# Waiting for the loaded weights in four groups, where each is needed, instead of once for all

**Profile.** How to read it: one execution, slowest core, us unless ns; L and a number is a source line. 1 busy time by engine, 2 the same in 40 slices (tenths; PEclk the granted TensorE clock), 3 DMA queues, 4 the chain that set the end, 5 groups by cost and what they waited for, 6 DMA issues and landing times.

```text
span 2307.0 us, 59821 instructions
## 1 busy us (share of the span) xinstructions
PE 2096.2 (91%) x18784; PEld 1689.4 (73%) x18784; DVE 1693.8 (73%) x5146; ACT 1263.8 (55%) x3342; POOL 1222.3 (53%) x1810
## 2 busy tenths in 40 slices
PE   4799899899887599999999999999999999999997
PEld 3688888888876377777777777777767777777775
DVE  3698898898985367676767676767777777777774
ACT  3565565565543255555656555556555555555552
POOL 1555645645645345455555545555566565655552
PEclk9999999999999799999999999999999999999999
DMA  3000000000003200000000000000000000000000
GB/s 101 1 6 6 10 5 6 10 5 6 10 6 126 84 2 1 0 0 0 0 0 0 0 0 0 0 1 11 10 14 9 14 9 14 9 9 14 9 14 10
DMA packets 33478, 30.64 MB, mean 13 GB/s; under 512 B 10382, under 2 KB 32228, under 8 KB 33380
## 3 DMA queue, kind: packets, MB, share of 16 engines
q1 hardware_dynamic: 33380, 29.32, 4.0%
HBM read 20.92 MB, written 8.39 MB: 13 GB/s over the span
## 4 chain that ended last, share of the span: by engine, by line
PE 49%; ACT 5%; issue 5%; DVE 4%; POOL 2%; DVEq 1%; ACTq 0%; POOLq 0%
PE f_H L1305 12%; PE f_H L1317 8%; PE f_F L1186 6%; PE f_F L1187 6%; ACT L1595 3%; PE f_O L1248 3%; PE f_T L1234 3%; PE f_O L1262 3%; PE f_F L1196 2%; PE f_S L1221 2%; ACT f_E L1595 2%; PE f_H L1308 1%; PE f_H L1292 1%; POOL f_rstd L1720 1%; DVE f_E L1417 1%
## 5 line engine op out<-in xcount | busy, mean ns | idle before, releaser
L1403 DVE CUSTOM_DVE_ANT_0 f_masked<-r_mask,f_S 128x192 f32<-128x192 f32 x512 | 154.8, 349 | 151.7 <-PE f_S L1221 151.7
L1595 ACT ACTIVATE f_E<-f_masked,f_nmax 128x192 f32<-128x192 f32 x512 | 227.9, 446 | 25.4 <-DVE f_nmax L1403 17.8
L1417 DVE TENSOR_SCALAR f_E<-f_E,f_rsum 128x192 f32<-128x192 f32 x512 | 213.0, 457 | 9.1
L1672 POOL TENSOR_TENSOR f_rn<-f_rf,r_nhalf 128x8 f32<-128x8 f32 x128 | 214.0, 1672 | 10.7
L1711 POOL COPY f_V<-f_V 128x512 f32<-128x512 f32 x64 | 39.3, 615 | 299.2 <-PE f_O L1262 299.2
L1678 POOL TENSOR_TENSOR f_rot<-f_rc,f_rs 128x512 f32<-128x512 f32 x128 | 162.9, 1273 | 50.9 <-DVE f_rs L1389 50.9
L1424 DVE COPY f_ET<-f_T 128x384 f32<-128x384 f32 x256 | 140.7, 550 | 56.4 <-PE f_T L1234 53.4
L1305 PEld LDWEIGHTS f_H<-f_zT,f_w 128*128 128x128 f32 x1280 | 156.6, 194 | 33.2 <-DVE f_zT L1463 16.1
L1305 PEld LDWEIGHTS f_H<-f_zT,r_w 128*128 128x128 f32 x1280 | 154.9, 192 | 30.8 <-issue 15.3
L1554 ACT ACTIVATE f_sq<-f_F 128x512 f32<-128x512 f32 x128 | 76.5, 597 | 175.0 <-PE f_F L1187 175.0
L552 DVE SCALAR_TENSOR_TENSOR a_conv<-a_pre,a_cw,a_conv 128x256 f32<-128x256 f32 x288 | 150.6, 580 | 17.6 <-ACT a_prem L700 17.6
(11 more groups left out here) (236 smaller groups left out, 6073.4 us busy)
## 6 DMA issues: line engine op xcount, KB each, us to landing
x_norm<-r_X SPq DMA_DIRECT2D x32, 128.0 KB, 1.7
f_xn<-x_norm SPq DMA_DIRECT2D x32, 128.0 KB, 2.1
out_dram<-f_y SPq DMA_DIRECT2D x32, 128.0 KB, 1.7
r_X<-in_x_dram SPq DMA_DIRECT2D x2, 1792.0 KB, 11.5
r_rope<-in_rope_dram SPq DMA_DIRECT2D x1, 2048.0 KB
r_wqkv<-in_wqkv_dram SPq DMA_DIRECT2D x1, 1536.0 KB
f_wqkv<-in_wqkv_dram SPq DMA_DIRECT2D x1, 1536.0 KB
r_w<-in_w_dram SPq DMA_DIRECT2D x1, 1364.0 KB
```

The costliest lines, as they stand in the source:

```text
L1403: low = dve.tensor_tensor_reduce(masked[g % 2][:, j, :], mask[:, window, j, :], S[j][:, (g % 2) * BAND:(g % 2 + 1) * BAND], 1.0, 3e38, ALU ...
L1417: share = dve.tensor_scalar(E[g % 2][:, j, :], E[g % 2][:, j, :], rsum[:, h:h + 1], None, ALU.mult)
L1595: e = act.activation(E[g % 2][:, j, :], masked[g % 2][:, j, :], ACT.Exp, scale=-1.0, bias=nmax[:, h:h + 1], accum_out=psum_e[:, h:h + 1])
L1672: pool.tensor_tensor(rn[:, part, :], rf[:, part, :], nhalf[:, 0:FH], ALU.pow).then_inc(rn_ready.sem, 1)
```

**Old kernel.**

| what | value |
|---|---|
| measured time, median of 3 runs | 2309.82 us (2308.35 to 2310.03) |
| the profiled execution's own time | 2308.79 us |
| its span | 2307.0 us |
| TensorE busy | 2096.2 us, 91% |
| VectorE busy | 1693.8 us, 73% |
| ScalarE busy | 1263.8 us, 55% |
| GpSimd busy | 1222.3 us, 53% |

**Computes.**

```python
q = silu(short_conv(x @ Wq, conv_q))          # conv of 4 taps along the sequence
k = silu(short_conv(x @ Wk, conv_k))
v = silu(short_conv(x @ Wv, conv_v))
mix_inp = silu(short_conv(x @ Wmix, conv_mix))
q, k = silu(q), silu(k)
beta, gamma = sigmoid(x @ Wb), sigmoid(x @ Wdec)
o_d, S = delta_rule_chunkwise(q, k, v, beta)  # 4 heads of 64
ema_out = ema_rule(v, gamma)
mix = sigmoid(mix_inp + mix_bias)
o = rms_norm((1 - mix) * o_d + mix * ema_out, rms_w)
x = layernorm(x + o @ Wo)
x = layernorm(x + ffn(x))                     # 2 layers: local attention, gated MLP
```

**Modification.** The loads are counted on four semaphores: the early rows of x (`early_loaded`), Wq, Wk and Wv (`wide_loaded`), Wdec, Wb and Wmix (`narrow_loaded`), and the nine others (`weights`). Each engine waits for a group at its first use. VectorE clears its tiles ahead of any load, and folds in another order. Wo is loaded behind the small ones, right ahead of the tables. ScalarE runs one small Tanh at its start.

```diff
+        spare = sb("spare", [P, 1])
...
         cmix = fb("cmix", [AH, CK])
         mbias = fb("mbias", [AH, 1])
...
         weights, folded, gathered, zeroed, stored = (sem(x) for x in ("weights", "folded", "gathered", "zeroed", "stored"))
...
+        early_loaded, wide_loaded, narrow_loaded = fsem("early_loaded"), fsem("wide_loaded"), fsem("narrow_loaded")
...
-        N_WEIGHTS = 15 + B
+        N_WEIGHTS = 8 + 1
...
         @block.tensor
         def _(pe):
...
-            pe.wait_ge(folded, 5)
-            pe.wait_ge(zeroed, N_ZEROED)
...
             def turn(bank, full, freed, tiles):
                 pe.wait_ge(*freed)
...
                 for b in range(B):
                     pe.wait_ge(*xT_ready(w, b))
                     pe.wait_ge(*bank_for_projections(fb_read, fbm_read, w, b))
+                    if w == 0 and b == 0:
+                        pe.wait_ge(wide_loaded, 16 * 3)
                     for f in range(4):
...
                     pe.wait_ge(*bank_for_projections(fc_read, fcm_read, w, 2 * b))
+                    if w == 0 and b == 0:
+                        pe.wait_ge(folded, 3)
                     for f in range(4):
...
             def averages(w, g):
+                if w == 0:
+                    pe.wait_ge(folded, 5)
+                    pe.wait_ge(zeroed, N_ZEROED)
...
             def products(w, g):
...
-            dve.wait_ge(weights, 16 * N_WEIGHTS)
+            dve.memset(wgate[:], 0.0).then_inc(gathered, 1)
+            for g in range(2):
+                dve.memset(gate[g][:], 0.0).then_inc(zeroed, 1)
+            for b in range(B):
+                dve.memset(St[b][:], 0.0).then_inc(zeroed, 1)
+            dve.wait_ge(narrow_loaded, 16 * 3)
+            dve.wait_ge(gathered, 1)
             dve.tensor_copy(wdecw[:].rearrange("p k (h d) -> p k h d", h=AH), wdec[:].unsqueeze(3).broadcast_to([P, 2, AH, DA]))\
                 .then_inc(folded, 1)
+            dve.tensor_copy(wgate[:, :, 0:AH], wmix[:]).then_inc(folded, 1)
+            dve.tensor_copy(wgate[:, :, BETA_AT:BETA_AT + AH], wbeta[:]).then_inc(folded, 1)
+            dve.wait_ge(weights, 16 * N_WEIGHTS)
             dve.tensor_scalar(woA[:].rearrange("p k n -> p (k n)"), woA[:].rearrange("p k n -> p (k n)"), rmsw[:], None, ALU.mult)\
                 .then_inc(folded, 1)
             dve.tensor_scalar(mhalf[:], mbias[:], 0.5, None, ALU.mult).then_inc(folded, 1)
-            dve.memset(wgate[:], 0.0).then_inc(gathered, 1)
-            for g in range(2):
-                dve.memset(gate[g][:], 0.0).then_inc(zeroed, 1)
-            dve.wait_ge(gathered, 1)
-            dve.tensor_copy(wgate[:, :, 0:AH], wmix[:]).then_inc(folded, 1)
-            dve.tensor_copy(wgate[:, :, BETA_AT:BETA_AT + AH], wbeta[:]).then_inc(folded, 1)
-            for b in range(B):
-                dve.memset(St[b][:], 0.0).then_inc(zeroed, 1)
             dve.wait_ge(zeroed, N_ZEROED)
...
             def projections(w, g):
...
         def _(act):
...
-            act.wait_ge(folded, 5)
-            act.wait_ge(zeroed, N_ZEROED)
+            act.activation(spare[:], nhalf[:, 0:1], ACT.Tanh)
...
             def gates(w, g, b):
                 act.wait_ge(*fc_full(w, 2 * b + 1))
...
             def projected(w, g, b):
                 act.wait_ge(*fb_full(w, b))
+                if isinstance(w, int) and w == 0 and b == 0:
+                    act.wait_ge(weights, 16 * N_WEIGHTS)
+                    act.wait_ge(zeroed, N_ZEROED)
...
                     act.wait_ge(*carried(w - 1, 1))
                 act.wait_ge(*s1_ready(w - 2, 1))
...
             def averages(w, g):
+                if isinstance(w, int) and w == 0:
+                    act.wait_ge(folded, 5)
                 act.wait_ge(*conv_done(w, NF * (CK - 1) - 1))
                 act.wait_ge(*s2_ready(w - 1))
...
-            pool.wait_ge(weights, 16 * N_WEIGHTS)
+            pool.wait_ge(early_loaded, 16 * B)
             pool.wait_ge(zeroed, N_ZEROED)
...
             def projections(w, g):
...
             def averages(w, g):
+                if isinstance(w, int) and w == 0:
+                    pool.wait_ge(weights, 16 * N_WEIGHTS)
                 pool.wait_ge(*ema_ready(w, 2 * B - 1))
...
                 pool.tensor_copy(est[:], ema[:, :, :, P - 1]).then_inc(est_ready.sem, 1)
...
             def rows(t, b):
...
-            def load(out, src):
-                sp.dma_start(out, src, allow_slow_non_contiguous=True).then_inc(weights, 16)
+            def load(out, src, loaded=weights):
+                sp.dma_start(out, src, allow_slow_non_contiguous=True).then_inc(loaded, 16)
...
             x_sb = X[:].rearrange("p (b w d) -> p b w d", b=B, w=NW)
             for b in range(B):
-                load(x_sb[:, b, 0:EARLY], rows(a["x"], b)[:, 0:EARLY])
+                load(x_sb[:, b, 0:EARLY], rows(a["x"], b)[:, 0:EARLY], early_loaded)
             for i, name in enumerate(("Wq", "Wk", "Wv")):
-                load(wA[:, :, i * D:(i + 1) * D], a[name].rearrange("(k p) n -> p k n", p=P))
-            for tile, name in ((wbeta, "Wb"), (wmix, "Wmix"), (wdec, "Wdec"), (woA, "Wo")):
-                load(tile[:], a[name].rearrange("(k p) n -> p k n", p=P))
+                load(wA[:, :, i * D:(i + 1) * D], a[name].rearrange("(k p) n -> p k n", p=P), wide_loaded)
+            for tile, name in ((wdec, "Wdec"), (wbeta, "Wb"), (wmix, "Wmix")):
+                load(tile[:], a[name].rearrange("(k p) n -> p k n", p=P), narrow_loaded)
             for e in range(2):
                 load(rmsw[DA * e:DA * (e + 1), :], a["rms_w"].rearrange("(p o) -> p o", o=1))
             for i, name in enumerate(("conv_q", "conv_k", "conv_v")):
                 load(cw[:, 2 * i:2 * i + 2, :], a[name].rearrange("(f p) c -> p f c", p=P))
             load(cmix[:], a["conv_mix"])
             load(mbias[:], a["mix_bias"].rearrange("(p o) -> p o", o=1))
+            load(woA[:], a["Wo"].rearrange("(k p) n -> p k n", p=P))
             load(tables[:], a["tables"].rearrange("p (i k) -> p i k", k=P))
             for b in range(B):
                 sp.dma_start(x_sb[:, b, EARLY:], rows(a["x"], b)[:, EARLY:]).then_inc(rows_loaded, 16)
```

**Estimate beforehand.** The prediction took the start, one chain behind the loads, to bound the kernel: 9.1 us earlier less 0.8 us coming back gives 8.3 us, so 2309.8 - 8.3 = 2301.5 us, range 2299.0 to 2304.8.

**Effect.** Change in run time: -0.43%.

In six runs of each, in turn, the changed kernel took 2300.53 us in the median (2298.97 to 2303.88), and the kernel before 2310.72 us (2308.35 to 2312.90). The ratio is 0.9957, with a 95% interval of 0.9944 to 0.9970: 10.2 us less by the medians, 7 to 13 us by the interval. A second series, made with the experiments, gave 2300.98 against 2310.93 us (ratio 0.9954, 0.9937 to 0.9970), again 10.0 us.

The account below looks back on a forecast made before the run.

Parts of the forecast that it names:

- nothing ran during the loads before: Start of the kernel before: only loads and table building run until the last awaited load lands.
- this start lies wholly on the path: From the loads to VectorE's first convolution at 33.88 us, each stage waits for the one before; nothing overlaps the start.
- the landing of the last loads would end ScalarE's wait: ScalarE's first scaled copy waits for all nine last loads, moving from 23.52 to about 14.4 us, by 9.1 us.
- the strongest way to no gain: Longer slow TensorE, or last loads landing 8 us later, at 22 us, behind X rows; about 2309.5 us or slightly above.
- GpSimd would start near 6 us: GpSimd's first row copy: its rows, issued first, would be there at about 6 us instead of 16.47.
- the clearing, said to cost nothing: VectorE's clearing at the start, claimed to cost nothing more on the path, like the folding and table load.
- The chain of 7.05 us: From GpSimd's first row copy to ScalarE's start, 7.05 us as before, so PSUM is full at about 13 us.
- the activation table load would leave the path: ScalarE's activation table load at the start was claimed to cost nothing more on the path.
- 0.8 us would come back by slow matmuls: Second projection group: TensorE idling some 3 us may run it slowly, costing 1.3 us, counted at 0.8 us.

Follow-up runs that it names:

- the repeat: The changed kernel once more with no edit, for a second trace; its profiled execution took 2300.98 us.

**Why the prediction was right, and the term that missed.**

The forecast was 2301.5 us against 2309.8 before, 8.3 us less. Measured were 2300.53 us against 2310.72, 10.2 us less with 7 to 13 us by the interval, and 10.0 us in a second series.

**The main cause.** The time went down by 10 us because the first stage of the pipeline starts 9.6 us earlier: ScalarE's first scaled copy of the projections began at 13.93 us instead of 23.52, since rows, transposes and the first projections now run while the last loads are under way. The work behind it is one chain through the engines, and it moved along. An experiment shows it: with GpSimd's first row copy alone held back until all weights were loaded, the scaled copy fell back by 6.3 us, to 20.27 us, and the time rose by 5.2 us, from 2300.98 to 2306.19 us. The rest of the start, 3.25 us, is the clearing, folding and table load taken out of the way.

**That nothing ran during the loads before, and that this start lies wholly on the path.** Right. No stage overlapped it, and the medians moved by as much as the start did, within their interval.

**That the landing of the last loads would end ScalarE's wait, at 14.0 to 14.7 us.** Right, at the early edge: 13.93 us in one trace and 14.10 in another, with the landing of the tables as what ended the wait. That the scaled copy waits for the taps on a counter of all nine last loads was foreseen. The output weights put next to the tables delayed nothing that can be seen (VectorE passed its wait for the tables at 13.97 us before and at 13.88 after), and the late rows of x did not hold the last loads back to 22 us, which had been named as the strongest way to no gain. That made the step 9.6 us where 9.1 had been said.

**That GpSimd would start near 6 us.** The rows were there, with 3.0 us per load from an issue at 2.00 us, but GpSimd started at 7.74 us, since it also waits for the cleared tiles, and VectorE begins to clear only at 6.20 us. So the clearing, said to cost nothing, did hold this chain back. (The folding, given as 1.5 us, kept VectorE busy for 1.3 us before; with the clearing it put 2.5 us between VectorE's start and GpSimd's.) The miss cost nothing in time: the projections were in PSUM at 12.98 us, against 13 us forecast, and ScalarE could not use them before 13.93 us. The forecast was close there by luck, because two errors cancelled. The chain of 7.05 us was taken over whole from the kernel before, although 1.28 us of it was the activation table load; from GpSimd's copy to the end of the projections it now takes 12.98 - 7.74 = 5.24 us.

**That the activation table load would leave the path.** Right, but not by the new Tanh. Without it the load still ran at 4.35 us and the time was not to be told apart, 2300.25 us. In the kernel before, the compiler's table load stood behind waits meant for the first copy, the one for TensorE's transposes among them, and started at 17.94 us; removing the two general waits freed it. In all these traces the load takes 1.28 us. The Trainium skill, "ScalarE: Activation LUTs", section "What ACT_TABLE_LOAD costs", gives about 1283 ns for the load; the trace agrees.

**That 0.8 us would come back by slow matmuls in the second group of projections.** The forecast held that TensorE might idle for some 3 us while ScalarE waits, and then run its second 16 projection matmuls as slowly as its first 16 (3.26 us instead of 1.95); this was counted at 0.8 us. Here the prediction missed. TensorE had other projections to do until 14.76 us and idled for 1.92 us in one trace and 1.26 us in another, where it had idled for 1.26 before, and the second group took 1.95 us in both, as before. What a pause of 3 us would have done is not tested. Of the 1.9 us between the forecast gain and the measured one, this term is 0.8 and the start, 9.6 instead of 9.1, is 0.5. The interval, 7 to 13 us, is too wide to tell such parts from the rest.

Slow stretches did come, but elsewhere. From VectorE's first convolution to its first layer-norm aggregate, two executions of the kernel before took 109.2 and 110.1 us. The changed kernel took 111.6 and 110.7, and the two variants, without the Tanh and with GpSimd held back, 111.7 and 111.9; the mean granted clock in the 60 us behind the first convolution was 0.86 and 0.83 against 0.80, 0.77, 0.80 and 0.77. Near the end, a piece of 15.15 and 16.45 us in the kernel before took 17.65 and 17.89 us in the changed one. So the idea that some of the gain comes back by a slower clock may be right, with the place wrong; whether it comes from the change or only from the execution stays open with two traces of each. Executions of one kernel do differ by as much: the two traces of the kernel before stood 1.2 us apart at 143 us and 1.6 us the other way near 1000 us. The Trainium skill, "TensorE: Matmul & The Clock Gate", section "What's actually happening", says of the slow matmuls at a start that their number varies from run to run. The traces agree: the changed kernel's first 16 projection matmuls took 3.08 us in one execution and 3.62 in another.

**What stayed open.** What counting the tables and the taps apart would still bring was not tried. By the trace, the projections were ready 0.95 us ahead of the wait's end (13.93 - 12.98), and 0.6 us in the repeat (14.10 - 13.51), so at most that is left there. The move of the output weights and the split of the other waits were not taken back one by one.

**What to carry to other kernels.**

A start that waits once for all loads is worth splitting where nothing else overlaps it. Price it by the first instruction at which the early chain and the last load meet again, and take that instruction's move, here 23.52 to 13.93 us, as the gain; once the early chain is there in time, a still faster branch ahead of that meeting adds nothing. Here a GpSimd start at 6 us instead of 7.74 would only have lengthened ScalarE's wait for the loads, by these start times.

Look at which instruction holds a wait. An automatic table load can stand behind waits meant for the activation that follows it and then starts late, at 17.94 us here instead of 4.35, without a line of the source saying so.

For a gain under half a per cent, compare medians of many runs and not the ends of two traces: here the traces ended 4.9 us apart and the medians 10.

**What the runs showed of the hardware.**

- The same kernel takes several ways to nearly the same end. Two executions of the kernel before, both of 2308.8 us, differ by 1.2 us at 143 us and by 1.6 us in the opposite sense near 1000 us. The changed kernel's two differ by 2.9 us at the last aggregate (2297.14 against 2294.26 us). Where the granted clock falls goes with it: in the stretches 36 to 48, 48 to 60 and 60 to 72 us its mean was 0.57, 0.72 and 0.72 in the first execution of the changed kernel and the same in the kernel without the Tanh, and these two stay within 0.5 us of each other at every aggregate; the second execution of the changed kernel had 0.86, 0.53 and 0.61.
- An activation table load takes 1.28 us here and nothing beside it: the first one before began at 17.94 us and the copy behind it at 19.24 us.
- The granted clock of the records does not show the slow first matmuls. In the changed kernel the stretch below reads 1.00, while the projection matmuls in it take 3.08 / 16 = 0.19 us each; later groups of the same matmuls, also at 1.00, take 1.95 / 16 = 0.12 us. Such a reading at the very start of a trace should be checked against the time of one matmul.

The windows of the changed kernel, the first projections and the second ones:

```profile
10.00:13.00 3.00, 3.00 (x19) 3.00 (x19) 0.00 (x0) 0.38 (x1) 0.40 (x1) 1.00 0.70 226
...
17.00:20.00 3.00, 3.00 (x29) 3.00 (x28) 0.00 (x0) 1.57 (x7) 0.00 (x0) 1.00 1.07 358
```
